# One launch of window attention, linear attention and a mixture of experts on eight cores: split bf16 products and split hidden layers replaced by fp32 products, with both LayerNorms' scalings moved to GpSimd

## The chip, the cores and the metric

The kernel runs on the eight cores of one Trainium2 chip, each with its own four images (32 in all) and a copy of all weights; no core waits for another. The metric is the device time in microseconds (us) of the slowest core. Each core has five engines that run side by side and meet at semaphores: PE (TensorE, matrix products into PSUM), DVE (VectorE), ACT (ScalarE), POOL (GpSimd) and SP, which here only issues DMAs. Every engine runs its own list of instructions in the order in which it is written, and an instruction that waits holds up all behind it.

## What is computed

An image has 16 x 16 tokens of 96 channels. The reference, cut to what matters:

```python
x = x + conv_attn(group_norm(x))       # 4 windows of 64 tokens, 12 heads of 8, softmax
t = t + linear_attn(layer_norm(t))     # per head k.T v times a Gaussian mask, no softmax
t = t + experts(layer_norm(t))
# experts:
probs = softmax(x @ gate_w + gate_b); masked = the best 2 of 4, renormalised
h = gelu(x @ w1[e] + b1[e]); y[e] = h @ w2[e] + b2[e]      # 96 -> 384 -> 96
out = sum over e of masked[e] * y[e]
```

## The kernel before, in words

All five lists are written out by hand, call by call, so a call's place in a list is its turn. An image is 256 tokens: two pairs of windows, 128 tokens each. Images 0 to 3 pass through the attention stages one after the other, staggered; the experts work on tiles of two images (512 tokens).

**First attention.** The GroupNorm's statistics pass through DVE, PE (`gmean`, L587; `gvar`, L591), DVE and POOL (a power of -1/2, L474) to `gn_apply` (L1364). Q and K (L597, L605) are each split into three bf16 parts by ACT (L1060, L1064) and DVE (L1371, L1376). SP writes the parts to DRAM and reads them back stacked (`spread`, `pack`), so that one bf16 product over 96 rows carries the six products of parts that an fp32 result needs. `scores_of` (L662, 12 products of 128 columns a pair) gives each token's scores; DVE takes the negated row maxima (L1384), splits them (L1393, L1395), PE transposes them (L673) and ACT puts them under the queries (L1095). `shifted_scores` (L687, 24 products of 64 columns a pair) gives the transposed scores less the maximum, ACT the exponential (L1103), `pv` (L701) the product with V, whose column of ones gives the sums. Then come copy, transpose, division (L1401, L1403), transpose back and the projection `y0` (L731).

**Second attention.** DVE adds the residual (L1409) and takes the LayerNorm's moments (L1414 to L1421), POOL takes the power (L479), DVE scales (`norm1`, L1428). PE transposes, multiplies by K and V weights (`kv`, L744), DVE and ACT make the features, PE sums them (L759), and three small products (L764, L769, `y1` L774) end it. The second LayerNorm follows the same road (L1452 to L1464, L484, `norm2` L1478).

**Experts.** For each chunk n of 128 hidden units (12 of them per tile, 24 in all), PE runs two products of 512 columns (`up`, L834, L835) and a quarter of a packed set of four with 32 rows each (L825). ACT takes the GELU twice (L1168, L1169), the second time rounded, DVE takes the rest of the rounding (L1568), and PE multiplies the two parts by the two parts of the second weight matrix in three products of 512 columns (`down`, L845 to L847). DVE scales and sums the experts (L1579, L1586); the weights of the mixture come through DRAM. POOL rounds the weights (L501, L510), between its powers. PE turns the sum back (L856) and DVE adds the residual (L1590).

**Filler.** `keep_busy` (L624) issues products of 256 bf16 columns whose result nobody reads, 188 in all, between the calls of the attention stages.

## Time and profile before

| what | us |
|---|---|
| time, median of 3 runs | 142.74 (141.62 to 143.84) |
| span of the profiled execution, slowest core (core 3) | 141.0 |
| fastest core of that execution (core 0) | 134.5 |
| PE busy, of it filler | 114.2, 32.0 |
| DVE, ACT, POOL busy | 93.7, 71.3, 41.4 |

For the profiled execution itself only the span is recorded, so the sums are made against the span of 141.0 us; the median of the runs lies 1.7 us above it. In the rows below, a start is counted from the span's beginning. A busy time of PE counts an instruction until its modelled end, so two that overlap are counted once; the distance from one start to the next is what PE can repeat.

### The profile page before, as it was taken

The numbers are of one execution on the slowest core, as the hardware profiler recorded it, in microseconds if no ns is written. First come the engines' busy times: TensorE is split into PE (matmuls) and PEld (weight loads), VectorE is DVE, ScalarE is ACT, GpSimd is POOL, SyncE is SP. The second block draws the span as 40 slices with busy tenths as digits, with TensorE's granted clock in tenths as the row PEclk, the third lists the DMA queues.
The fourth block names the chain that finished last, engine by engine and source line by source line (L and its number), as shares of the span: only waits on it lengthen the run. The fifth ranks groups of instructions, "written<-read, shape, count | busy, mean of one in ns | idle before, by whom it ended". The sixth has DMA issues, their size and how long they took to land.

```text
span 141.0 us, 2945 instructions; the slowest of 8 cores (134.5 to 141.0 us)
## 1 busy us (share of the span) xinstructions
PE 114.2 (81%) x1089; PEld 81.7 (58%) x1089; DVE 93.7 (66%) x271; ACT 71.3 (51%) x140; POOL 41.4 (29%) x70
## 2 busy tenths in 40 slices
PE   1119998399769996899959999988889998599951
PEld 0115676367556884588747768656566664476731
DVE  1877848173434289669349846868568997867991
ACT  3104025006616246444823684199998889078900
POOL 7670290060012039206404560026103255000000
PEclk9999999658965599599999999999999999779996
DMA  2701329913781511012640000062000000070011
GB/s 36 174 25 54 101 56 212 262 48 91 153 298 45 158 48 42 20 57 63 208 125 0 5 5 2 2 161 63 0 5 0 0 0 0 2 214 12 2 55 57
DMA packets 7552, 10.07 MB, mean 71 GB/s; under 512 B 689, under 2 KB 5938, under 8 KB 7346
## 3 DMA queue, kind: packets, MB, share of 16 engines
q1 hardware_dynamic: 7538, 9.89, 25.6%
q8 instruction: 8, 0.13, 0.4%
q14 instruction: 6, 0.05, 0.1%
HBM read 7.12 MB, written 2.77 MB: 70 GB/s over the span
## 4 chain that ended last, share of the span: by engine, by line
PE 47%; DVE 23%; issue 12%; ACT 11%; POOLq 3%; POOL 3%; DVEq 0%
PE ps L624 13%; ACT hidden L1168 4%; PE ps L701 3%; ACT hidden_part L1169 3%; POOLq L62 3%; PE ps L662 3%; PE ps L834 2%; DVE neg_max L1384 2%; PE ps L687 2%; PE ps L597 2%; PE ps L835 2%; PE ps L616 2%; DVE xh L1364 2%; PE ps L845 1%; PE ps L846 1%
## 5 line engine op out<-in xcount | busy, mean ns | idle before, releaser
L624 PE MATMUL ps<-ident_b 128*128 128x256 bf16 x188 | 32.0, 311 | 0.0
L624 PEld LDWEIGHTS ps<-ident_b 128*128 128x128 bf16 x188 | 19.3, 111 | 5.3 <-issue 0.5
L1168 ACT ACTIVATE hidden<-ps,params 128x512 f32<-128x512 f32 x24 | 16.6, 691 | 5.6 <-PE ps L847 4.3
L1568 DVE TENSOR_TENSOR hidden_part<-hidden,hidden_part 128x512 fp32r<-128x512 f32 x24 | 16.2, 690 | 2.7 <-ACT hidden_part L1169 2.6
L1169 ACT ACTIVATE hidden_part<-ps,params 128x512 fp32r<-128x512 f32 x24 | 16.5, 688 | 0.0
L1384 DVE TENSOR_REDUCE neg_max<-ps 128x12 f32<-128x768 f32 x8 | 7.6, 952 | 9.0 <-PE ps L662 9.0
L1095 ACT ACTIVATE q_packed<-ps 24x768 bf16<-24x768 bf16 x8 | 6.4, 803 | 10.4 <-PE ps L673 10.2
L1060 ACT ACTIVATE parts<-ps 96x256 bf16<-96x256 f32 x8 | 3.0, 377 | 15.5 <-PE ps L597 14.1
L834 PE MATMUL ps<-in_a,up_a 128*128 128x512 f32 x24 | 10.8, 448 | 0.0
L845 PE MATMUL ps<-hidden_part,down_part 128*96 128x512 f32 x24 | 10.5, 438 | 0.3 <-DVE hidden_part L1568 0.3
L662 PE MATMUL ps<-k_split,q_packed 96*64 96x128 bf16 x96 | 5.5, 267 | 6.4 <-issue 6.4
L846 PE MATMUL ps<-hidden_part,down_part 128*96 128x512 f32 x24 | 9.9, 413 | 0.0
L847 PE MATMUL ps<-hidden_part,down_part 128*96 128x512 f32 x24 | 9.9, 411 | 0.0
L835 PE MATMUL ps<-in_b,up_b 128*128 128x512 f32 x24 | 9.7, 405 | 0.0
L484 POOL TENSOR_TENSOR ln_rstd<-ln_var,minus_half 128x2 f32<-128x2 f32 x4 | 3.6, 906 | 18.4 <-DVE ln_var L1464 18.4
L1103 ACT ACTIVATE probs<-ps 128x768 f32<-128x768 f32 x8 | 6.5, 808 | 4.4 <-PE ps L687 4.4
L662 PEld LDWEIGHTS ps<-k_split,q_packed 96*64 96x64 bf16 x96 | 4.0, 137 | 8.0 <-issue 7.7
L479 POOL TENSOR_TENSOR ln_rstd<-ln_var,minus_half 128x2 f32<-128x2 f32 x4 | 2.8, 709 | 17.8 <-DVE ln_var L1421 17.8
L474 POOL TENSOR_TENSOR gn_rstd<-gn_var,minus_half 96x1 f32<-96x1 f32 x4 | 3.0, 744 | 16.2 <-DVE gn_var L1360 16.2
L834 PEld LDWEIGHTS ps<-in_a,up_a 128*128 128x128 f32 x24 | 4.8, 200 | 2.4 <-issue 1.5
L701 PE MATMUL ps<-probs,v_heads 128*32 128x64 f32 x192 | 6.0, 245 | 0.0
L597 PE MATMUL ps<-xh,wqkv 97*96 97x256 f32 x8 | 3.4, 520 | 3.1 <-DVE xh L1364 3.0
(171 smaller groups left out, 251.4 us busy)
## 6 DMA issues: line engine op xcount, KB each, us to landing
stage<-mix_dram SPq DMA_DIRECT2D x2, 768.0 KB, 5.1
parts_dram<-parts SPq DMA_DIRECT2D x8, 144.0 KB, 3.3
q_packed<-parts_dram SPq DMA_DIRECT2D x8, 144.0 KB
k_split<-parts_dram SPq DMA_DIRECT2D x8, 144.0 KB
parts_dram<-parts SPq DMA_DIRECT2D x8, 96.0 KB, 3.3
stage<-w_a SPq DMA_DIRECT2D x1, 768.0 KB, 8.8
stage<-w_b SPq DMA_DIRECT2D x1, 768.0 KB, 8.3
stage<-w_down SPq DMA_DIRECT2D x1, 576.0 KB, 6.1
```

Source lines behind the costliest of these rows:

```text
L624: pe.matmul(ps[:, bank, 0:FILL], ident_b[:, :], ident_b[:, :].unsqueeze(1).broadcast_to([128, FILL // 128, 128]), start=True, stop=True)
L662: last = pe.matmul(s_ps[w2 * T:(w2 + 1) * T, hp // 3, 2 * (hp % 3):2 * (hp % 3) + 2, :], q_packed[b % 2][0:KROWS, hp, at:at + T], k_split[ ...
L701: last = pe.matmul(o_ps[third * VW:(third + 1) * VW, r * N + w * T:r * N + (w + 1) * T], v_heads[b % 2][:, w, hp, :], probs[g % 2][:, hp, ...
L834: pe.matmul(up_bank(t, n), up_a[:, e, cols], in_a[t][:, :], start=False, stop=False)
L835: pe.matmul(up_bank(t, n), up_b[:, e, cols], in_b[t][:, :], start=False, stop=True).then_inc(up_ready, 1)
L845: pe.matmul(down_ps[e % 2], w[0], h[0][:, :], start=c == 0, stop=False)
L846: pe.matmul(down_ps[e % 2], w[1], h[0][:, :], start=False, stop=False)
L847: pe.matmul(down_ps[e % 2], w[0], h[1][:, :], start=False, stop=c == CH - 1).then_inc(down_done, 1)
L1168: act.activation(hidden[n % 4][:, :], up_bank(t, n), ACT.Gelu, bias=bias).then_inc(hidden_ready, 1)
L1169: act.activation(hidden_parts[n % 4][0][:, :], up_bank(t, n), ACT.Gelu, bias=bias)\
L1384: dve.tensor_reduce(neg_max[g % 2][:, :].rearrange("p (b h) -> p b h", b=2), s_ps, AX.X, ALU.max, negate=True).then_inc(neg_max_ready, 1)
L1568: dve.tensor_tensor(hidden_parts[n % 4][1][:, :], hidden[n % 4][:, :], hidden_parts[n % 4][0][:, :].bitcast(F32), ALU.subtract).then_inc(h ...
```

## The change

The same results are computed with other operations; the host's part is as before.

- Q and K stay fp32. One padded product each gives Q and K with heads in four groups of 32 rows; DVE multiplies K by a mask of heads (`mask_keys`), and the scores are fp32 products over 32 rows. The maxima are taken once per image (1536 columns), transposed, and added to Q by DVE (`shift_q`). No part of the attention goes through DRAM.
- V and its sums come out in token order, so `pv` has 18 columns and the copy and the first transpose behind it are gone. GroupNorm reads PSUM.
- The experts' hidden layer is not split: one GELU a chunk, and the fp32 hidden chunk is the stationary operand of four fp32 products of 96 columns (one for every 128 tokens). The result is in token order; DVE mixes it with one scalar per token, from PSUM, and the mixture weights no longer pass through DRAM, nor is there a transpose at the end. The biases of `w2` enter PSUM by one product per expert.
- The inputs of the experts' first products are moved between partitions by SP's DMAs (14 for each tile) rather than computed by extra transposes.
- `norm1` and `norm2` are on POOL. `norm2` writes 128 columns where DVE wrote 256.
- Filler is 52 products of 128 columns. All lists are in a new order.

The core of the diff:

```diff
-PRODUCTS = ((0, 0), (0, 1), (0, 2), (1, 0), (1, 1), (2, 0))
...
-def pack(b, s):
...
-    half = KROWS // 2
-    for odd in range(2):
-        rows = slice(odd * half, (odd + 1) * half)
-        dst = k_split[b % 2][rows, odd, :, :] if s else q_packed[b % 2][rows, :, :]
-        src = parts_dram[b, s, :, odd * HP * HD:(odd + 1) * HP * HD, :]
-        load(dst.rearrange("p h n -> p (h n)"), src.rearrange("a (d h) n -> a d (h n)", h=HP),
-             packed_loaded[b][s])
+def move_parts(b):
+    t, cols = b // BT, slice((b % BT) * N, (b % BT + 1) * N)
+    sp.wait_ge(in_a_ready, b + 1)
+    for r in range(4):
+        sp.dma_start(in_c[t][r * G3:(r + 1) * G3, cols].bitcast(F32), in_a[t][0:G3, cols].bitcast(F32))\
+            .then_inc(parts_moved[t], 16)
+    sp.dma_start(in_b[t][0:2 * G3, cols].bitcast(F32), in_a[t][G3:3 * G3, cols].bitcast(F32))\
+            .then_inc(parts_moved[t], 16)
+def move_rest(b):
+    t, cols = b // BT, slice((b % BT) * N, (b % BT + 1) * N)
+    sp.wait_ge(in_rest_ready, b + 1)
+    sp.dma_start(in_a[t][3 * G3:4 * G3, cols].bitcast(F32), in_rest[b][3 * G3:4 * G3, :].bitcast(F32))\
+            .then_inc(rest_moved[t], 16)
+    sp.dma_start(in_b[t][2 * G3:4 * G3, cols].bitcast(F32), in_rest[b][G3:3 * G3, :].bitcast(F32))\
+            .then_inc(rest_moved[t], 16)
...
+def norm1(b):
+    pool.wait_ge(ln1_rstd_ready, b + 1)
+    for p in range(NP):
+        last = pool.tensor_scalar(h1[b % 2][:, p, :], t1[b][:, p, :], ln1_mv[b][:, p, 0:1],
+                                 ln1_rstd[b][:, p:p + 1], ALU.subtract, ALU.mult)
+    last.then_inc(h1_ready, 1)
...
+def norm2(b):
+    pool.wait_ge(ln2_rstd_ready, b + 1)
+    for p in range(NP):
+        t = t2[:, b * NP + p, :]
+        thirds = bass.AP(tensor=t.tensor, offset=t.offset + G3,
+                         ap=[list(t.ap[0]), [G3, 2], [-G3, 2], [1, G3]])
+        last = pool.tensor_scalar(h2[b % 2][:, p, :, :, :], thirds, ln2_mv[b][:, p, 0:1], ln2_rstd[b][:, p:p + 1],
+                                 ALU.subtract, ALU.mult)
+    last.then_inc(h2_ready, 1)
...
-def keep_busy(bank, times):
-    for _ in range(times):
-        pe.matmul(ps[:, bank, 0:FILL], ident_b[:, :],
-                  ident_b[:, :].unsqueeze(1).broadcast_to([128, FILL // 128, 128]), start=True, stop=True)
+def keep_busy(bank, times):
+    for _ in range(times):
+        pe.matmul(ps[:, bank, 384:512], idle_w[:, :], idle_w[:, :], start=True, stop=True)
...
-    for hp in range(HP):
-        for w2 in range(2):
-            at = (2 * p + w2) * T
-            last = pe.matmul(s_ps[w2 * T:(w2 + 1) * T, hp // 3, 2 * (hp % 3):2 * (hp % 3) + 2, :],
-                             q_packed[b % 2][0:KROWS, hp, at:at + T],
-                             k_split[b % 2][0:KROWS, :, hp, at:at + T], start=True, stop=True)
+def scores_of(b):
+    pe.wait_ge(q_copied, b + 1)
+    pe.wait_ge(k_masked, b + 1)
+    pe.wait_ge(v_copied, b + 1)
+    if b:
+        pe.wait_ge(q_shifted, b)
+    for p in range(NP):
+        for w2 in range(2):
+            cols = slice((2 * p + w2) * T, (2 * p + w2 + 1) * T)
+            for g in range(GR):
+                rows = slice(32 * g, 32 * g + 32)
+                dst = ps[w2 * T:(w2 + 1) * T, g, 0:JH * NP * T].rearrange("p (j q s) -> p j q s", j=JH, s=T)
+                last = pe.matmul(dst[:, :, p, :], q_sb[b % 2][rows, cols], k_m[b % 2][rows, :, cols],
+                                 start=True, stop=True)
+    last.then_inc(scores_ready, 1)
...
-                last = pe.matmul(pT_ps[odd * T:(odd + 1) * T, hp // 3, at:at + T],
-                                 k_split[b % 2][:, odd, hp, tokens], q_packed[b % 2][:, hp, tokens],
-                                 start=True, stop=True)
+    for w2 in range(2):
+        cols = slice((2 * p + w2) * T, (2 * p + w2 + 1) * T)
+        for j in range(JH):
+            at = j * TP + w2 * T
+            for half in range(2):
+                for odd in range(2):
+                    rows = slice(64 * half + 32 * odd, 64 * half + 32 * odd + 32)
+                    last = pe.matmul(ps[odd * T:(odd + 1) * T, D_BANK + half, at:at + T],
+                                     k_m[b % 2][rows, j, cols], q_sb[b % 2][rows, cols], start=True, stop=True)
...
+def pv(b, p):
+    g = NP * b + p
+    pe.wait_ge(probs_ready, g + 1)
...
+        for w2 in range(2):
+            last = pe.matmul(o_ps(b)[w2 * T:(w2 + 1) * T, p, 2 * hp:2 * hp + 2, :].rearrange("p h d -> p (h d)"),
+                             probs[g % 2][:, hp, w2 * T:(w2 + 1) * T], v_bd[b % 2][:, 2 * p + w2, hp, :],
+                             start=True, stop=True)
+    last.then_inc(pv_done, 1)
...
-def down(t, n):
...
-    cols = slice(c * C, (c + 1) * C)
-    w, h = [part[:, e, cols] for part in down_parts], hidden_parts[n % 4]
-    pe.matmul(down_ps[e % 2], w[0], h[0][:, :], start=c == 0, stop=False)
-    pe.matmul(down_ps[e % 2], w[1], h[0][:, :], start=False, stop=False)
-    pe.matmul(down_ps[e % 2], w[0], h[1][:, :], start=False, stop=c == CH - 1).then_inc(down_done, 1)
+def down(t, n):
+    e, c = n // CH, n % CH
+    g, done = NE * t + e, NC * t + n
...
+    if c == 0:
+        if g >= 2:
+            pe.wait_ge(mixed, g - 1)
+        else:
+            pe.wait_ge(probs_ready, NP * NB)
+        pe.matmul(down_ps(g), pick[:, :], b2_parts[:, e:e + 1, :].broadcast_to([C, FP, C]),
+                  start=True, stop=False)
+    pe.wait_ge(hidden_ready, done + 1)
+    for q in range(FP):
+        last = pe.matmul(down_ps(g)[:, q, :], hidden[done % HIDDENS][:, q * TP:(q + 1) * TP],
+                         down_w[:, e, c * C:(c + 1) * C], start=False, stop=c == CH - 1 and q == FP - 1)
+    last.then_inc(down_done, 1)
...
-    act.activation(hidden[n % 4][:, :], up_bank(t, n), ACT.Gelu, bias=bias).then_inc(hidden_ready, 1)
-    act.activation(hidden_parts[n % 4][0][:, :], up_bank(t, n), ACT.Gelu, bias=bias)\
-        .then_inc(hidden_part1, 1)
+    act.activation(hidden[done % HIDDENS][:, :], up_ps(n), ACT.Gelu, bias=up_bias[:, n:n + 1])\
+        .then_inc(hidden_ready, 1)
...
-def hidden_rest(t, n):
-    done = NC * t + n
-    dve.wait_ge(hidden_part1, done + 1)
-    dve.wait_ge(hidden_ready, done + 1)
-    if done >= 4:
-        dve.wait_ge(down_done, done - 3)
-    dve.tensor_tensor(hidden_parts[n % 4][1][:, :], hidden[n % 4][:, :],
-                      hidden_parts[n % 4][0][:, :].bitcast(F32), ALU.subtract).then_inc(hidden_part2, 1)
-def norm1(b):
-    dve.wait_ge(ln1_rstd_ready, b + 1)
-    if b >= 2:
-        dve.wait_ge(h1T_ready, b - 1)
-    for p in range(NP):
-        last = dve.tensor_scalar(h1[b % 2][:, p, :], t1[b][:, p, :], ln1_mv[b][:, p, 0:1],
-                                 ln1_rstd[b][:, p:p + 1], ALU.subtract, ALU.mult)
-    last.then_inc(h1_ready, 1)
...
+def mask_keys(b):
+    dve.tensor_tensor(k_m[b % 2][:, :, :], k_ps.unsqueeze(1).broadcast_to([128, JH, N]),
+                      key_mask[:, :].unsqueeze(2).broadcast_to([128, JH, N]), ALU.mult).then_inc(k_masked, 1)
+def maxima(b):
+    spare = neg_max[b % 2][:, :, :].rearrange("p (g r) q -> p g (r q)", g=GR)
+    dve.tensor_reduce(spare[:, :, NP * JH * HD:NP * (JH * HD + JH)], s_ps, AX.X, ALU.max, negate=True)\
+        .then_inc(neg_max_ready, 1)
+def shift_q(b):
+    dve.wait_ge(maxT_ready, b + 1)
+    dve.tensor_tensor(q_sb[b % 2][:, :], q_sb[b % 2][:, :], maxT_ps, ALU.add).then_inc(q_shifted, 1)
+def mix(t, e):
+    for q in range(FP):
+        so_far = y_acc[t][:, q, :] if e else t2[:, t * FP + q, :]
+        last = dve.scalar_tensor_tensor(y_acc[t][:, q, :], down_ps(g)[:, q, :],
+                                        g_mix[:, t * FP + q, e:e + 1], so_far, ALU.mult, ALU.add)
+    last.then_inc(mixed, 1)
```

On PE, the first image from its Q to its first product with V. Before (`L662` are the scores, `L673` the transposed maxima, `L624` filler):

```order
L662 MATMUL ps<-k_split,q_packed 64x128 x12
L591 MATMUL ps<-gn_spread,group_mean 96x1
L616 MATMUL ps<-wqkv,xh 64x48 x8
L624 MATMUL ps<-ident_b 128x256 x5
L662 MATMUL ps<-k_split,q_packed 64x128 x12
L624 MATMUL ps<-ident_b 128x256
L673 MATMUL ps<-ident_b,neg_max_parts 24x128
L624 MATMUL ps<-ident_b 128x256 x3
L597 MATMUL ps<-xh,wqkv 96x256
L624 MATMUL ps<-ident_b 128x256 x7
```

And with the change (`L641`, `L651`, `L662` are Q, K and V, `L678` the scores of the whole image, `L687` the transposed maxima, `L702` the shifted scores of a pair, `L597` filler):

```order
L641 MATMUL ps<-xh,wq_pad 128x256
L651 MATMUL ps<-xh,wk_pad 128x256
L662 MATMUL ps<-wv_pad,xh 64x108 x8
L621 MATMUL ps<-ident,x_in 96x128 x2
L678 MATMUL ps<-k_m,q_sb 64x3x64 x16
L628 MATMUL ps<-gn_mv,deviation 96x1
L621 MATMUL ps<-ident,x_in 96x128 x2
L597 MATMUL ps<-idle_w 128x128 x8
L651 MATMUL ps<-xh,wk_pad 128x256
L687 MATMUL ps<-ident,neg_max 128x128 x2
L662 MATMUL ps<-wv_pad,xh 64x108 x8
```

The scores follow their own projections at once, and K, V and Q of the next image lie behind the first image's maxima.

On PE, in the experts of the second tile, before (two chunks):

```order
L845 MATMUL ps<-hidden_part_0,down_part 96x512
L846 MATMUL ps<-hidden_part_0,down_part 96x512
L847 MATMUL ps<-hidden_part_1,down_part 96x512
L825 MATMUL ps<-in_c,up_c 128x512 x4
L834 MATMUL ps<-in_a,up_a 128x512
L835 MATMUL ps<-in_b,up_b 128x512
```

And with the change, at the step from the first tile to the second (`L855` is `down`, `L851` the biases):

```order
L855 MATMUL ps<-down_w,hidden 128x96 x4
L820 MATMUL ps<-in_a,up_a 128x512 x4
L829 MATMUL ps<-in_c,up_c 128x512 x4
L835 MATMUL ps<-in_b,up_b 128x512 x2
L855 MATMUL ps<-down_w,hidden 128x96 x4
L851 MATMUL ps<-b_parts,pick 128x384
L855 MATMUL ps<-down_w,hidden 128x96 x4
L835 MATMUL ps<-in_b,up_b 128x512
```

Three products of 512 columns became four fp32 products of 96, and the first tile's last `down` is behind the second tile's first `up`.

On POOL, with the change, between the powers (`L487`, `L492`) and the rounding of weights (`L515` to `L533`):

```order
L487 TENSOR_TENSOR ln_rstd<-ln_var,minus_half 128x2
L498 TENSOR_SCALAR h_1<-t_1,ln_mv,ln_rstd 128x96 x2
L492 TENSOR_TENSOR ln_rstd<-ln_var,minus_half 128x2
L509 TENSOR_SCALAR h_0<-t,ln_mv,ln_rstd 128x128 x2
L515 CAST up_a<-stage_a 128x384 x2
L524 TENSOR_TENSOR up_b<-stage_b,up_b 64x384
L478 TENSOR_TENSOR in_rest<-h2T,in_a 128x256
L492 TENSOR_TENSOR ln_rstd<-ln_var,minus_half 128x2
L509 TENSOR_SCALAR h_1<-t,ln_mv,ln_rstd 128x128 x2
```

The scalings (`L498`, `L509`) stand right behind their powers, and the rest of the first image's expert input (`L478`) behind three pieces of weights.

## Rows read from the trace of the kernel before

**Rows 1.** The cores: span and mean granted clock of TensorE.

```profile
core 0: 134.5 us, clock 0.972
core 3: 141.0 us, clock 0.906
```

**Rows 2.** Busy by stretch: PE, PEld, DVE, ACT, POOL, then PEclk, DMA share, GB/s.

```profile
40.00:50.00 10.00, 10.00 (x104) 7.62 (x105) 4.67 (x12) 3.38 (x9) 1.41 (x3) 0.51 0.49 142
91.00:110.00 19.00, 16.91 (x92) 11.53 (x93) 13.39 (x43) 18.27 (x32) 5.42 (x5) 1.00 0.17 43
110.00:141.00 31.00, 24.26 (x108) 15.85 (x106) 23.93 (x51) 18.18 (x33) 4.15 (x2) 0.90 0.13 39
```

**Rows 3.** The chain that ended last, in order of time: start, us, what.

```profile
24.10 2.81 issue
26.91 0.85 PE ps L662 x12
```

**Rows 4.** The timeline's start: start, us, engine, line, operation.

```profile
2.46 0.42 SPq L354 DMA_DIRECT2D params<-w_params  x1
2.96 0.65 PE L582 MATMUL ps<-ident,x_in 128*96 128x128 f32 x2 [2.96 <-DMA x_in<-x]
8.42 2.12 DVE L1364 TENSOR_SCALAR xh<-xT,gn_mean,gn_rstd 96x256 f32<-96x256 f32 x1 [0.29 <-POOL gn_rstd L474]
```

**Rows 5.** DMA issues: KB each, us from issue to landing.

```profile
params<-w_params SPq DMA_DIRECT2D x1, 316.0 KB, 8.6
x_in<-x SPq DMA_DIRECT2D x1, 96.0 KB, 2.1
```

**Rows 6.** PE's timeline at full clock (the last row at half).

```profile
19.86 0.67 PE L616 MATMUL ps<-wqkv,xh 97*64 97x48 f32 x16
81.08 0.65 PE L701 MATMUL ps<-probs,v_heads 128*32 128x64 f32 x24
88.22 0.65 PE L731 MATMUL ps<-params,oT_sb 97*128 97x96 f32 x4
88.70 0.49 PE L624 MATMUL ps<-ident_b 128*128 128x256 bf16 x3
91.11 0.50 PE L825 MATMUL ps<-in_c,up_c 32*128 32x512 f32 x4 [0.15 <-issue]
128.01 0.50 PE L825 MATMUL ps<-in_c,up_c 32*128 32x512 f32 x4
128.44 0.50 PE L834 MATMUL ps<-in_a,up_a 128*128 128x512 f32 x1
129.25 0.39 PE L835 MATMUL ps<-in_b,up_b 128*128 128x512 f32 x1
129.48 0.39 PE L845 MATMUL ps<-hidden_part,down_part 128*96 128x512 f32 x1
48.11 1.01 PE L731 MATMUL ps<-params,oT_sb 97*128 97x96 f32 x4
```

**Rows 7.** Groups of DVE, ACT and POOL instructions: count, busy, mean ns, idle before.

```profile
L1384 DVE TENSOR_REDUCE neg_max<-ps 128x12 f32<-128x768 f32 x8 | 7.6, 952 | 9.0 <-PE ps L662 9.0
L1371 DVE TENSOR_TENSOR rest<-ps,parts 96x256 f32<-96x256 f32 x8 | 3.3, 415 | 3.7 <-ACT parts L1060 3.6
L1428 DVE TENSOR_SCALAR h<-t,ln_mv,ln_rstd 128x96 f32<-128x96 f32 x8 | 2.6, 371 | 0.0
L1168 ACT ACTIVATE hidden<-ps,params 128x512 f32<-128x512 f32 x24 | 16.6, 691 | 5.6 <-PE ps L847 4.3 <-PE ps L835 1.1
L1103 ACT ACTIVATE probs<-ps 128x768 f32<-128x768 f32 x8 | 6.5, 808 | 4.4 <-PE ps L687 4.4
L510 POOL TENSOR_TENSOR down_part<-stage,down_part 128x288 fp32r<-128x288 f32 x4 | 3.1, 795 | 0.0
L517 POOL TENSOR_TENSOR g_exp<-euler,g_shift 128x16 f32<-128x16 f32 x1 | 3.9, 3881 | 4.2 <-DVE g_shift L1518 4.2
```

**Rows 8.** The end of the timeline.

```profile
138.13 0.56 DVE L1590 TENSOR_TENSOR out_sb<-ps,t 128x384 f32<-128x384 f32 x1 [0.64 <-PE ps L856]
```

1918 lines of the change are left out of this document (867 added, 1051 removed).

## The prediction

> **What bounds the kernel now.** I read the cores first [rows 1]: they run from 134.5 to 141.0 us, and the longer a core takes, the lower its mean granted clock (0.972 against 0.906). Then busy time by stretch [rows 2], then the chain of waits [rows 3], and single rows for prices [rows 4 to 8]. The first expert products run at 91.1 us [rows 6]. From 91 to 110 us ACT is the bound (18.3 of 19 us, two GELUs a chunk), after it PE and DVE are each busy about 24 of 31 us. Before 91 us no engine is short of time: of PE's work 32 us are filler, and the chain goes over the images' round trips: the first scores wait 2.8 us for parts from DRAM and start only at 26.9 [rows 3]. So the first 91 us are latency, the last 50 are work.
>
> The sum is made against the span of 141.0 us; the median of the runs is 1.7 us higher.
>
> **Start, to the first scores: 12.7 us (26.9 before).** x arrives as before at 2.96, and the statistics come no later [rows 4]. The GroupNorm chain loses its copy to SBUF and two small DVE steps, and `gn_apply` took 2.12 us at its first call, beside POOL's clearing of tiles that are now gone, against 0.42 for another DVE pass over 256 columns [rows 4, 7]. I put xh at 8.1, Q at 9.3, K and V at 11.6 at half clock. ACT's list holds `bias_rows` ahead of `copy_q(0)`; it waits for params, issued at 2.46 and landing 8.6 us later, at 11.1, with as many bytes ahead of them as before [rows 4, 5]. Three short copies, then those of Q and V: 12.7. The wait hides behind V.
>
> **The attention front, to the last exponential: 40 us, ends at 52.5.** Prices first.
> - fp32 columns: eight products of 48 columns took 0.67 us, 0.084 each, so 0.45 for 256 columns [rows 6]. Q and K: 0.9. V, 8 times 108 columns: 1.1 to 1.5.
> - Scores, 16 products of 192 columns over 32 rows: one after another 16 x 0.33 = 5.3. Four products of 32 rows in separate row groups took 0.43 from start to next start, where four products over all rows take 4 x 0.23 = 0.92 [rows 6]. With four in flight it is 1.3, with the measured factor 2.1 it is 2.5. I take 1.5, as the fixed part of the 0.43 is paid once here.
> - Shifted scores, a pair: 24 products of 64 columns. `pv` of before, 12 products of 64 fp32 columns in three column groups, took 0.65 [rows 6]; with four groups twice as many take 1.0, one after another 2.7. I take 1.0.
> - `pv` now: 12 products of 18 columns a pair, 0.7 by the same row.
> - DVE: the reduction over 768 columns takes 0.95, a product over 256 takes 0.42 [rows 7]; the difference is 1.04 ns a column. The reduction over 1536 columns then costs 1.75, the masking of K (768) 0.95. Before, one image had 1.9 us of maxima plus splits; now 1.75 without splits.
>
> One image's own chain is: scores 1.5, maxima 1.8, K of the next image and the transposed maximum 0.9, `shift_q` 0.45, shifted scores 1.2, exponential 0.8 [rows 7], the same again 2.0, `pv` 0.9, division 0.7 (two passes over PSUM at the slope above): 10.2 us. Each step holds its price and 0.1 to 0.2 for the hand-over. The next image cannot project before these maxima are out (same banks) nor score before `shift_q`, so images overlap only in their second halves; what they save there is spent on the second attention of images 0 and 1, which stands between (2.9 us of PE and 4 of DVE an image). I walked the lists with these prices and got scores at 12.7, 19.4, 31.5 and 40.5, and the last exponential at 52.5: 10 us an image. As a check, in this stretch DVE has 35 us and PE 40 us of work (some 3 of them filler), so neither is dense, but neither has much room either.
>
> **To the first expert product: 3.5 us, at 56.** The second image's input is rounded at about 51.2; SP issues five DMAs for the parts (0.4 us each, as the 0.42 of the params issue), then two for the rest, and such a DMA lands about 2.1 us after it is issued [rows 4, 5]: 51.2 + 2.0 + 0.8 + 2.0 = 56. POOL's queue ahead of `rest_in(1)`, pieces of at most 0.8 each [rows 7], ends just before.
>
> **The experts: 43.9 us of PE.** Of one chunk, `up` costs as before 0.23 + 0.23 + 0.43/4 = 0.57 [rows 6]. `down` was 3 x 0.23 = 0.69. Now it is eight records (two for each fp32 product) with 128 stationary and 96 moving columns. The row of just this shape is `y0`: four records in 0.48 us from start to next start (88.22 to 88.70), 0.12 each [rows 6], so 0.96 a chunk. By columns alone it would be 4 x 0.168 = 0.67; the difference is the load of a new stationary operand for every record. The low end is 24 x 0.67 = 16.1, the high end 24 x 0.96 = 23.0; I take the row of the same shape.
>
> The Trainium skill (TensorE: Matmul & The Clock Gate, section LDWEIGHTS) gives such a load as its columns over 1.2, 107 ns for 128, whatever the rows. By that rule `down` would be 24 x 8 x 0.107 = 20.5 us; it speaks against the change in the same way as the row.
>
> So PE has 24 x 0.57 + 23.0 + 1.3 (biases) = 38.0, and images 2 and 3: 24 records each of the second attention and the gate at 0.12, 5.8 us. Together 43.8, and I keep 43.9 from the walk. That is more PE work a chunk than before, 1.53 against 1.26. It replaces ACT's two GELUs (2 x 0.69) and DVE's 0.69 a chunk by one GELU: ACT has 16.6 us of GELUs and some 8 of copies and tables, DVE about 20, both hidden. If PE were ever faster, ACT would be next, far off.
>
> **Stalls in the experts: 2.5 us.** The first GELU waits for its table behind the features of image 2, about 1 us. At the step to the second tile `up_c_of(1, 0)` stands ahead of the last `down` and waits for `move_parts(3)`, whose five DMAs SP issues behind `move_rest(3)`: rounding 0.8, rest 0.8, issues 2.8, landing 2.0 = 6.4 us behind the last transpose, covered by 5.5 of PE work; and other small waits. The second gate's power on POOL (3.9 us [rows 7]) is covered by 10 us of products.
>
> **POOL's scalings.** On DVE two of `norm1` cost 2 x 0.37 [rows 7], all in line. POOL's price isn't shown: the bounds are 0.27 (its subtraction over 288 columns, 0.795, scaled to 96) and 0.8 (that row unscaled, if the fixed part rules) [rows 7]. I take 0.4, so the road is as long as before, since the hand-over from POOL to DVE falls away, and DVE is freed of about 8 us. The high end costs 0.8 us for each LayerNorm, of which some four are waited for: +3.
>
> The Trainium skill (GPSIMD Engine Reference, section 3.1) measures GpSimd 1.96 times slower than VectorE in an elementwise addition. Taken for these passes it would make 0.73 of 0.37 and add 2.6 us in place of nothing.
>
> **End: 3.1 us.** Last half mixed 0.7, then as before from DVE's end (138.69) to the span's end, 2.3 [rows 8].
>
> **Clock: 3 us.** All this is at full clock, save the start. The slowest core of before lost 6.5 us to the fastest [rows 1]; with less filler and a shorter run I take half.
>
> 56 + 43.9 + 2.5 + 3.1 + 3 = 108.5 for the span, 32.5 less than before: 35 gained ahead of the experts, half a microsecond in them (91.1 to the last pass took 47.6, now 47.1), and 3 set aside for the clock. With 1.7 for the median: **110 us**.
>
> **The rivals.** (Less than 2% is what a measurement cannot tell from no change, about 3 us.)
> 1. *As summed*: 103 to 117. Chance 0.62.
> 2. *The row groups don't run side by side.* Scores 5.3 and shifted scores 2.7 a pair: 3.8 + 3.4 us more for each image, 29 in all, some 10 of it in PE's room: 128. For it: nothing in this trace has K of 32 rows in fp32. Against it: the 0.43 us of four 32-row products. With the factor 2.1 in both, 118 to 122. Chance 0.14.
> 3. *Queues in order.* POOL's powers and scalings stand behind weight pieces, SP's moves behind each other, ACT's copies behind waits. Each late hand-over of 1 us stops PE, and it happens some ten times: 120. For it: before, PE had 7 us idle of 31 in the same stage [rows 2]. Chance 0.12.
> 4. *PE loads weights behind the stream*, 0.67 a chunk: 7 us less, 103; with a denser front, 98. Chance 0.08.
> 5. *The clock stays at its lower level.* Filler is cut from 32 us to 3, and core 3 had 0.51, the level of 1.2 GHz, from 40 to 50 us with PE busy all the time [rows 2]. There the four records of `y0` span 1.01 us instead of 0.65 [rows 6], 0.12 more for each step, so `down` rises by 192 x 0.12 = 23, `up` doubles (+13.7) and the front gains some 20: 110 + 57 = 167. It decides (slower than 145.6) once about two thirds of the span are at the low level. Against it: in the experts PE works without a gap, and that is where before shows 0.90 to 1.00. Chance 0.02.
> 6. *It does nothing*, for instance all gain of the front lost again to waits for DMA moves: 141. Chance 0.02.
>
> What I forecast is case 1. The range leaves out the tails of 2, 4 and 5: **101 to 123**. Faster by over 2%: 0.96; within 2%: 0.02; slower: 0.02.
>
> **What would show it.** First scores at 12 to 14 us; four images' scores about 10 us apart; scores of an image 1.3 to 2.5 us, of a pair's shifted scores about 1; first `up` at 54 to 58; `down` 0.9 to 1.0 us a chunk with PE busy over nine tenths; ACT under 0.7 busy in the experts; POOL's scaling 0.3 to 0.5 us. It is wrong if the front's period is 13 us or more (then DVE's 1.75 us and the bank waits add up), if `down` streams at 0.67, or if POOL's scalings take 0.8 or more.

## The result, and the profile after

The changed kernel takes **130.1 us** (median of 4 runs, 129.6 to 130.7), the kernel before 143.3 beside it. The ratio is 0.911, 95% interval 0.903 to 0.920. I had forecast 110, with a range of 101 to 123: the sign was right, but three fifths of the forecast gain of 32.7 us did not come, and the time lies outside the range. Times here are medians of all runs of a kernel, ratios are taken from its undisturbed runs alone, and where no ratio stands too few of those were left.

The page of the changed kernel, its slowest core (core 2): span, engines, and the span in 40 slices of 3.2 us.

```profile
span 129.0 us, 3096 instructions; the slowest of 8 cores (116.0 to 129.0 us)
PE 116.6 (90%) x1272; PEld 97.4 (75%) x1272; DVE 50.4 (39%) x179; ACT 44.3 (34%) x90; POOL 41.0 (32%) x81
PE   3899999999999999989994799999996399999991
PEclk9999999999999999999599559999999755699999
```

PE is busy 90% of the span, DVE 39%: the kernel is now one long stream on TensorE. Two things don't fit. The cores run one program on data of the same size, yet end 13 us apart. And PEclk shows nines through the first 60 us, so the front seems to run at full clock. Mean granted clocks don't sort the cores either, as they did before [rows 1]: core 2 has 0.921 and core 1, 12 us shorter, 0.912.

The durations tell what the clock column does not. TensorE has two levels, 1.2 and 2.4 GHz; below, the step up to the higher one is called the rise, a step back the fall. These are rows of TensorE's timeline: start, duration, line, operation. First core 2, the slowest.

```profile
10.11 1.71 PE L662 MATMUL ps<-wv_pad,xh 97*64 97x108 f32 x16
17.67 1.71 PE L662 MATMUL ps<-wv_pad,xh 97*64 97x108 f32 x16
37.55 1.71 PE L662 MATMUL ps<-wv_pad,xh 97*64 97x108 f32 x16
46.45 1.71 PE L662 MATMUL ps<-wv_pad,xh 97*64 97x108 f32 x16
54.45 0.91 PE L678 MATMUL ps<-k_m,q_sb 32*64 32x192 f32 x32
```

Then core 1 of the same execution.

```profile
9.84 1.71 PE L662 MATMUL ps<-wv_pad,xh 97*64 97x108 f32 x16
17.41 1.71 PE L662 MATMUL ps<-wv_pad,xh 97*64 97x108 f32 x16
32.21 0.96 PE L662 MATMUL ps<-wv_pad,xh 97*64 97x108 f32 x16
37.73 0.96 PE L662 MATMUL ps<-wv_pad,xh 97*64 97x108 f32 x16 [0.50 <-DVE neg_max L1381]
```

V of an image, sixteen records of the same shape, takes 1.71 us or 0.96, nothing between. On core 1 the step from one to the other comes at about 27 us, on cores 0 and 5 between 31 and 34, on the other five at 51. Every other product changes at the same moment (the 48 records of shifted scores from 1.56 to 0.93). So TensorE of core 2 sits at its lower level, 1.2 GHz, from 10 to 51 us, while it is busy 40.6 of these 41 us, and it rises at another time on each core. The first expert product comes at 61.8 us on core 1 and at 71.7 on core 2: ten of the twelve microseconds between them are this.

The other loss is the step to the second tile. TensorE on core 2:

```profile
71.69 1.22 PE L820 MATMUL ps<-in_a,up_a 128*128 128x512 f32 x2 [2.14 <-DMA in_b<-in_rest]
99.95 1.20 PE L820 MATMUL ps<-in_a,up_a 128*128 128x512 f32 x4 [1.22 <-DMA in_b<-in_rest]
103.10 0.80 PE L829 MATMUL ps<-in_c,up_c 32*128 32x512 f32 x4 [1.95 <-DMA in_b<-in_a]
```

SyncE's queue in the same stretch (start, time of the issues, line):

```profile
92.86 2.42 SPq L370 DMA_DIRECT2D in_c<-in_a  x4
95.32 0.59 SPq L372 DMA_DIRECT2D in_b<-in_a  x1
95.96 0.59 SPq L378 DMA_DIRECT2D in_a<-in_rest  x1
96.59 0.59 SPq L380 DMA_DIRECT2D in_b<-in_rest  x1
97.23 0.59 SPq L378 DMA_DIRECT2D in_a<-in_rest  x1
97.87 0.59 SPq L380 DMA_DIRECT2D in_b<-in_rest  x1
98.51 2.49 SPq L370 DMA_DIRECT2D in_c<-in_a  x4
101.04 0.59 SPq L372 DMA_DIRECT2D in_b<-in_a  x1
```

Fourteen issues of 0.6 us each, back to back, 8.8 us in one queue; I had taken 0.4 each, as the issue of params cost [rows 4]. TensorE waits 1.2 and 1.95 us for them, and behind the waits it works at the lower level again (granted clock 0.63 from 99 to 110 us; from the first of eight `down` records to the next operation it is 1.56 us there and 0.81 to 0.89 elsewhere).

Last, groups of the page: line, engine, operation, count, then busy, mean ns, idle before.

```profile
L1381 DVE TENSOR_REDUCE neg_max<-ps 128x24 f32<-128x1536 f32 x4 | 7.0, 1754 | 3.1 <-PE ps L678 3.1
L498 POOL TENSOR_SCALAR h<-t,ln_mv,ln_rstd 128x96 f32<-128x96 f32 x8 | 5.5, 692 | 0.4
L509 POOL TENSOR_SCALAR h<-t,ln_mv,ln_rstd 128x128 f32<-128x128 f32 x8 | 6.3, 798 | 0.4
```

The reduction is as forecast (1.75). The scalings take 0.69 and 0.80 us on GpSimd, not 0.4.

So the theory to test: **(A)** TensorE stays at 1.2 GHz until 27 to 51 us, what the program gives it to do early decides when it rises, and the slowest of eight cores sets the time; **(B)** the moves are held by one queue's issues, and a wait for them can cost the clock as well. Rivals: **(C)** the scalings on GpSimd, **(D)** the filler multiplies zeros, which counts for nothing, **(E)** the filler is ballast and the clock is given by something else.

### The profile page after: what moved, and what is told of

The parts are those of the page before. It is cut to its first block, busy times and chain, and to the rows that moved or that the text cites. A ratio compares the mean times of both kernels' runs of the same rounds, so it can differ in the third digit from the quotient of the medians.

```text
span 129.0 us, 3096 instructions; the slowest of 8 cores (116.0 to 129.0 us)
## 1 busy us (share of the span) xinstructions
PE 116.6 (90%) x1272; PEld 97.4 (75%) x1272; DVE 50.4 (39%) x179; ACT 44.3 (34%) x90; POOL 41.0 (32%) x81
## 3 DMA queue, kind: packets, MB, share of 16 engines
q1 hardware_dynamic: 3376, 4.65, 13.9%
## 4 chain that ended last, share of the span: by engine, by line
PE 77%; SPq 9%; DMA 6%; DVE 2%; ACT 2%; issue 1%; DVEq 0%
PE ps L855 12%; PE ps L702 7%; PE ps L835 6%; SPq L370 6%; PE ps L719 5%; PE ps L662 5%; PE ps L820 5%; PE ps L678 4%; PE ps L763 3%; PE ps L651 3%; PE ps L748 3%; PE ps L641 3%; PE ps L829 3%; DMA x_in<-x 2%; PE ps L597 2%; PE ps L870 2%
## 5 line engine op out<-in xcount | busy, mean ns | idle before, releaser
L855 PEld LDWEIGHTS ps<-down_w,hidden 128*128 128x128 f32 x168 | 24.0, 212 | 0.8
L855 PE MATMUL ps<-down_w,hidden 128*128 128x96 f32 x168 | 24.2, 293 | 0.0
L1194 ACT ACTIVATE hidden<-ps,params 128x512 f32<-128x512 f32 x24 | 15.4, 684 | 22.3 <-PE ps L835 22.1
L702 PEld LDWEIGHTS ps<-q_sb,k_m 32*64 32x64 f32 x384 | 9.6, 187 | 2.4 <-issue 1.8
L702 PE MATMUL ps<-q_sb,k_m 32*64 32x64 f32 x384 | 10.5, 278 | 0.0
L487 POOL TENSOR_TENSOR ln_rstd<-ln_var,minus_half 128x2 f32<-128x2 f32 x4 | 2.9, 719 | 23.0 <-DVE ln_var L1410 23.0
L719 PE MATMUL ps<-v_bd,probs 128*64 128x18 f32 x192 | 8.6, 242 | 0.2 <-ACT probs L1139 0.2
L719 PEld LDWEIGHTS ps<-v_bd,probs 128*64 128x64 f32 x192 | 8.4, 182 | 0.4 <-issue 0.3
L597 PE MATMUL ps<-idle_w 128*128 128x128 bf16 x52 | 6.7, 287 | 2.2 <-DVE idle_w L1281 2.2
L1381 DVE TENSOR_REDUCE neg_max<-ps 128x24 f32<-128x1536 f32 x4 | 7.0, 1754 | 3.1 <-PE ps L678 3.1
L492 POOL TENSOR_TENSOR ln_rstd<-ln_var,minus_half 128x2 f32<-128x2 f32 x4 | 2.9, 720 | 13.9 <-DVE ln_var L1437 13.9
L597 PEld LDWEIGHTS ps<-idle_w 128*128 128x128 bf16 x52 | 5.4, 139 | 2.4 <-DVE idle_w L1281 2.2
L482 POOL TENSOR_TENSOR gn_rstd<-gn_var,minus_half 96x1 f32<-96x1 f32 x4 | 2.2, 559 | 15.4 <-DVE gn_var L1357 15.4
L662 PE MATMUL ps<-wv_pad,xh 97*64 97x108 f32 x64 | 6.8, 394 | 0.0
L662 PEld LDWEIGHTS ps<-wv_pad,xh 97*64 97x64 f32 x64 | 5.5, 224 | 1.3 <-issue 1.2
L509 POOL TENSOR_SCALAR h<-t,ln_mv,ln_rstd 128x128 f32<-128x128 f32 x8 | 6.3, 798 | 0.4
```

The source lines that it names most:

```text
L509: last = pool.tensor_scalar(h2[b % 2][:, p, :, :, :], thirds, ln2_mv[b][:, p, 0:1], ln2_rstd[b][:, p:p + 1], ALU.subtract, ALU.mult)
L597: pe.matmul(ps[:, bank, 384:512], idle_w[:, :], idle_w[:, :], start=True, stop=True)
L662: last = pe.matmul(v_ps[odd * T:(odd + 1) * T, w, :], xh[b][:, w * T:(w + 1) * T], wv_pad[:, odd, :, :, :].rearrange("p h a d -> p (h a d) ...
L702: last = pe.matmul(ps[odd * T:(odd + 1) * T, D_BANK + half, at:at + T], k_m[b % 2][rows, j, cols], q_sb[b % 2][rows, cols], start=True, st ...
L719: last = pe.matmul(o_ps(b)[w2 * T:(w2 + 1) * T, p, 2 * hp:2 * hp + 2, :].rearrange("p h d -> p (h d)"), probs[g % 2][:, hp, w2 * T:(w2 + 1 ...
L855: last = pe.matmul(down_ps(g)[:, q, :], hidden[done % HIDDENS][:, q * TP:(q + 1) * TP], down_w[:, e, c * C:(c + 1) * C], start=False, stop ...
```

## The experiments

Each kernel ran beside the kernel before on the same chip; the edits are made to the changed kernel unless the text says otherwise.

**No filler at all** (every `busy_shifted` and `busy_max` call taken out of TensorE's list).

> All 52 filler products (128x128, 6.7 us of TensorE's time) are left out, nothing else. Theory (TensorE stays at its lower level for the first 27 to 51 us, and what it does in that time decides when it rises): the rise comes no earlier, so V of all four images takes 1.7 us and the first expert product comes at 72 us or later on most cores; 130 to 140 us. Rival (the filler is only ballast that stands in the way, TensorE's level is given by something else): each product left out is time won on the path, 124 to 128 us.

Measured: 129.6 us, ratio to before 0.899 (0.891 to 0.907). Neither came. The rise spread over the cores as before (28 us on cores 0, 4 and 6, 51 on core 7). The 52 filler products of the changed kernel win nothing that shows in the time, and cost nothing.

**Ones instead of zeros.**

```diff
-                dve.memset(idle_w[:, :], 0.0).then_inc(idle_set, 1)
+                dve.memset(idle_w[:, :], 1.0).then_inc(idle_set, 1)
```

> The filler multiplies ones by ones instead of zeros by zeros; same number and place. Theory (when TensorE rises depends on how much work it has, not on the values): 129 to 131 us as before. Rival (zeros draw no activity, non-zero filler does): the rise comes before 20 us on every core, 114 to 120 us.

Measured: 127.5 us, 0.884 (0.867 to 0.901). Three cores rose at 16 us, the other five at 28 to 37. That is between the two. The interval ends just short of the changed kernel's (0.903 to 0.920) and meets that of the kernel without filler, and since two cores rose at 16 us also with the changed kernel's own filler of zeros (in the run with moves from two engines, below), this alone decides nothing. The kernel with 28 products of zeros and the one with four edits, below, say more.

**More filler early.** The tile of zeros is set first (VectorE's `clear_pads`, not in the cut), 48 instead of 27 filler products stand ahead of Q of image 0, and 18 instead of 8 behind the last transposition of x.

```diff
-            busy_shifted(0, 8)
+            busy_shifted(0, 20)
             x_transpose(0)
...
             x_transpose(3)
-            busy_shifted(0, 8)
+            busy_shifted(0, 18)
```

> The filler's zeros are set first of all on VectorE, the filler ahead of and between the first products goes from 27 to 48 products, and the 8 behind the fourth image's transposition become 18; group statistics of image 0 and 1 trade two places. Theory (the early work of TensorE decides when it rises): TensorE rises before 20 us on every core, V of image 1 takes 0.96 us, first expert product at 58 to 62 us on every core, 114 to 120 us, and the spread between cores falls below 5 us. Rival (the filler of zeros does not count, or the level is given by something else): same rise at 27 to 51 us, 130 to 133 us.

Measured: 124.2 us, 0.850 (0.837 to 0.864). All eight cores have V of image 0 at 0.96 us. Five of them reach the experts at 56.0 to 56.7 us, where the prediction had put them. The other three fall back and get there at 62 to 66. The fall can be seen as it happens; core 0, TensorE's timeline:

```profile
16.94 0.53 PE L678 MATMUL ps<-k_m,q_sb 32*64 32x192 f32 x3
18.96 0.74 PE L678 MATMUL ps<-k_m,q_sb 32*64 32x192 f32 x23 [1.49 <-issue]
19.55 1.48 PE L702 MATMUL ps<-q_sb,k_m 32*64 32x64 f32 x46
```

In the middle of one block of scores TensorE has nothing to do for 1.49 us and waits for nothing recorded; then the shifted scores take 1.48 instead of 0.93 us. Seven of the eight cores show such a gap there, 0.39 to 1.49 us, and the two with 1.1 us or more fell, as did core 6 with 0.55 and a second gap of 0.86. It stands right behind the end of the weights' transfer, and the page counts ten packets of instructions in a DMA queue of their own, in this kernel as in the changed one. How long a gap is does not settle the fall: core 2 had 0.82 us there and kept its level.

**The same, and w_a loaded later.**

```diff
             load_b()
+            sp.wait_ge(xh_ready, 3)
             load_a()
```

> The kernel with the early filler (124.2 us), and the 768 KB of w_a are loaded only once the third image's scaled rows are ready. Theory (the 0.4 to 1.5 us in which TensorE waits for nothing recorded, at 17 to 19 us, is its instructions coming late behind the weights' transfer, and the longest of these gaps drop its level): the gap goes or falls under 0.4 us, no core falls between 16 and 24 us, the first expert product comes at 56 to 57 us on all eight: 112 to 117 us. Rival (the gap is of the program): same gap, 122 to 125 us.

Measured: 116.6 us (124.2 without the later load, on another chip). The gap in these scores is gone on all eight cores, and no core falls between 16 and 24 us; the scores of image 1 run through in one piece:

```profile
16.89 0.91 PE L679 MATMUL ps<-k_m,q_sb 32*64 32x192 f32 x32
17.59 0.90 PE L703 MATMUL ps<-q_sb,k_m 32*64 32x64 f32 x48
```

Seven cores start the experts at 54.7 to 56.3 us (core 3, which rose later, at 59.7). That the missing thing was the program's own instructions is argued, not shown; that the gap goes when these 768 KB come later is shown.

**Early filler, and more of it from 42 to 56 us** (38 products there instead of 13; w_a as in the changed kernel).

> The kernel with the early filler (124.2 us), and 25 more filler products between 42 and 56 us (21 ahead of and 13 to 38 in all where there were 13). Theory (TensorE falls at 46 us, since what it does from 40 us on are products with few columns and short waits): with the filler it stays up on most cores, the last two shifted products take 0.93 instead of 1.56 us and the expert products until 66 us 0.6 to 0.9 instead of 1.2 to 1.6: first expert product 2 to 3 us earlier in spite of 1.5 us of filler, 4 to 8 us in all on the cores that had kept their level before, 116 to 121 us. Rival (filler there is only in the way): 1 to 2 us slower, 125 to 127 us.

Measured: 122.2 us; the single runs went from 117.5 to 127.9. On cores 0 and 1 the granted clock stays at 1.00 from 40 to 55 us, where in the kernel without this filler core 2 had 0.50, and the last shifted scores take 0.93 instead of 1.56. Others fell all the same. It helps some cores and is no cure; whether it wins time is not shown.

**Which half of the early filler?** Only the start (48 products, then 8):

> Half of the early filler: zeros set first on VectorE and 48 instead of 27 filler products ahead of the first projection, but 8 and not 18 behind the fourth transposition. Theory (the amount of filler in the first 7 us makes TensorE rise ahead of image 0's projections): V of image 0 takes 0.96 us on most cores, as with both halves (7 of 8 cores), 122 to 126 us. Rival (the 18 later ones did it): the rise comes at 27 to 51 us, 128 to 131 us.

Measured: 127.4 us; single runs from 121.8 to 130.8, cores from 105 to 129. Three of the profiled cores held the rise; core 5 had it and lost it in a wait of 1.85 us for the copy of V; four rose at 28 to 35 us. Only the products behind the last transposition, one number changed:

```diff
             x_transpose(3)
-            busy_shifted(0, 8)
+            busy_shifted(0, 28)
```

> The other half: 28 instead of 8 filler products behind the fourth transposition (2.1 us more of them at the lower level), the start as in the changed kernel. Theory (a denser stretch at 15 us lifts TensorE there, where the kernel before had its own): V of image 1, at 18 to 20 us, takes 0.96 us on most cores and the first expert product comes at 60 to 62 us, 120 to 125 us. Rival (only the very first microseconds count, or the later filler is only in the way): rise at 27 to 51 us, 130 to 133 us.

Measured: **117.6 us**, 0.815 (0.806 to 0.823), all four runs within 1.7 us. All eight cores have V of image 1 at 0.96 us. Core 2, and core 4's block of filler:

```profile
14.58 3.19 PE L597 MATMUL ps<-idle_w 128*128 128x128 bf16 x28
17.56 0.83 PE L651 MATMUL ps<-xh,wk_pad 97*128 97x256 f32 x2
18.55 0.96 PE L662 MATMUL ps<-wv_pad,xh 97*64 97x108 f32 x16
14.23 1.73 PE L597 MATMUL ps<-idle_w 128*128 128x128 bf16 x28
```

On seven cores the block begins at the lower level and takes 2.5 to 3.2 us; core 4 had risen just before it, and there it takes 1.73.

Twenty products more, 2 us of TensorE's time, and the kernel is 12.5 us faster. This is the strongest evidence for (A), against (E), and, since these are products of zeros, against (D). Whether it is the place of the block, its length or its density that counts was not separated.

**Does the kernel before need its filler?** (`range(times)` became `range(0)` in before's `keep_busy`; all waits kept.)

> The kernel before with its filler products left out and all their waits kept. Theory (its filler, 32 us of TensorE's time, is what holds TensorE up): TensorE is at the lower level for most of the front, 150 to 165 us. Rival (its work alone holds the level as well): 140 to 144 us, or faster, since 188 products are gone.

Measured: 148.4 us, 1.028 (1.016 to 1.040). Both numbers were wrong. The clock did what the theory says. Q of image 1 and of image 2 (before's line 597; 0.67 and 0.89 us with the filler) on core 0:

```profile
18.78 1.14 PE L597 MATMUL ps<-xh,wqkv 97*96 97x256 f32 x2 [2.13 <-issue]
31.02 1.14 PE L597 MATMUL ps<-xh,wqkv 97*96 97x256 f32 x2 [0.31 <-DVE xh L1364]
```

Q of image 3 still takes 1.06 us on all eight cores, at 51 to 54 us, and on core 7 the granted clock is 0.50 from 40 to 60 us. But the time grew by 4 us only. That is a net: the run also leaves out 188 products, 32 us of TensorE's time, and how much of them lay on the path was not measured. The reading that fits: in the kernel before TensorE waits for round trips through DRAM, so a slow TensorE hides in them; the change took those waits away, and with them the cover. It is argued from this one run, not shown.

**The moves from two engines.** The part moves of image 3 are issued by ScalarE, behind its last GELU of the first tile.

```diff
-            move_parts(3)
...
             gelu(0, 11)
+            move_parts_act(3)
```

> The five part moves of image 3 are issued by ScalarE, behind its gelu(0, 11), instead of by SyncE behind the nine of images 2 and 3. Theory (the second tile's moves are held by 14 issues of 0.6 us in one queue): the last move lands some 3 us earlier, the wait of TensorE ahead of the tile's first up_c product (1.95 us) goes, the one ahead of its first up_a product (1.2 us) stays, and TensorE's fall behind it may go: the stage from the first expert product is 2 to 5 us shorter, 125 to 128 us in all. Rival (the moves are bound by the transfers or by the data): nothing, 130 us.

Measured: 125.7 us, 0.861 (0.842 to 0.880). Core 4, the queues of ScalarE and SyncE and the wait of TensorE:

```profile
79.06 2.52 ACTq L1187 DMA_DIRECT2D in_c<-in_a  x4
81.61 0.62 ACTq L1189 DMA_DIRECT2D in_b<-in_a  x1
81.92 0.61 SPq L380 DMA_DIRECT2D in_b<-in_rest  x1
84.01 1.19 PE L819 MATMUL ps<-in_a,up_a 128*128 128x512 f32 x4 [1.23 <-DMA in_b<-in_rest]
```

The wait ahead of `up_c` is gone on all eight cores, as (B) says; that ahead of `up_a` stays, 1.1 to 1.3 us. On this core the products behind it run at the full level (eight `down` records span 1.03 us in the timeline; 1.85 in the changed kernel on core 2), and so they do on three others; four cores fell. So a wait of this length can cost the level and need not. Some of the 4 us is luck of the rise: two cores rose at 16 us in this run with the changed kernel's own filler. Fewer issues instead of a second queue, one transfer for the four copies, was planned too and gave no time; that remedy is untested.

**Scalings back on VectorE.**

> Both scalings go back from GpSimd to VectorE (16 instructions), each a few calls behind its moments in VectorE's order; all else as in the changed kernel. Theory (the scalings on GpSimd cost 0.69 and 0.80 us each, some 0.3 to 0.4 more than VectorE needs, but most of it lies beside TensorE's slow work): per core at the same rise of TensorE 0 to 2 us, so 127 to 131 us. Rival (GpSimd's scalings are where the missing 20 us went): 112 to 118 us.

Measured: 129.9 us, 0.902 (0.891 to 0.913), the same as with GpSimd. (C) is out, at the lower level.

**Four edits together** (early filler, w_a late, filler from 42 us, moves from two engines).

> The four edits at once: early filler, w_a loaded late, more filler between 42 and 56 us, image 3's parts issued by ScalarE. Theory (each takes away its own part of the slow clock or of the queue): first expert product at 55 to 56 us on most cores, stage from there to the end 50 us, 107 to 112 us. Rival (the edits win the same time, the slowest of eight cores still sets it): 113 to 117 us, as with the first two alone (116.6).

Measured: 116.1 us, 0.802 (0.798 to 0.807): the rival. Two of eight cores missed the early rise (V of image 0 at 1.71 us) and reached the experts at 62.6 and 63.1 us against 56.2 to 59.0 on the rest; the slowest sets the time. With the scalings on VectorE as well:

> The kernel with the four edits, and both scalings on VectorE again. Theory (at full clock the chain through moments, scaling and transposition is nearer to the end, so GpSimd's 0.69 and 0.80 us show more than at the slow clock, yet other work covers most): 0 to 2 us faster than with the four edits alone. Rival (VectorE is the fuller engine in the front and its maxima get later by the scalings): 1 to 3 us slower than with the four edits alone.

Measured: 114.5 us, 0.798 (0.793 to 0.802), an interval that meets the one before. With ones in the filler:

> The kernel with the four edits, and the filler multiplies ones instead of zeros. Theory (how much TensorE does decides its level, not the values; the 2.6 us that ones won alone lie within what the cores spread): within 1.5 us of the four edits alone. Rival (non-zero values count for more): all eight cores rise before 10 us and hold, the spread between cores falls to 2 us, 2 to 4 us faster than with the four edits alone.

Measured: 114.6 us, within 1.5 us, and one core still rose late: as the theory had it. With the 28 products of zeros above, (D) falls; a small effect of the values is not excluded. With the rest moves earlier in SyncE's list:

```diff
-            move_parts(2)
+            move_parts(2, (0, 1))
             move_rest(2)
             move_rest(3)
+            move_parts(2, (2, 3), False)
```

> The kernel with the four edits, and SyncE issues the rest of images 2 and 3 behind the first three part moves of image 2, the other two part moves last. Theory (the tile's first up_a product waits for the rest moves, 1.2 us, the first up_c product has about a microsecond in hand): that wait falls to under 0.3 us, 0.5 to 1.5 us faster than with the four edits alone. Rival (GpSimd delivers the rest too late for the place to matter, or the part moves become the last): no difference.

Measured: **111.9 us**, 0.785 (0.780 to 0.789): 4.2 us less by the medians, 2.5 by the ratios, where I had expected 0.5 to 1.5. TensorE at the step, core 2, without this edit (first two rows) and with it:

```profile
84.48 2.07 PE L820 MATMUL ps<-in_a,up_a 128*128 128x512 f32 x4 [1.24 <-DMA in_b<-in_rest]
86.48 0.80 PE L829 MATMUL ps<-in_c,up_c 32*128 32x512 f32 x4
80.59 1.20 PE L822 MATMUL ps<-in_a,up_a 128*128 128x512 f32 x4
81.73 0.51 PE L831 MATMUL ps<-in_c,up_c 32*128 32x512 f32 x4
```

The wait of 1.1 to 1.2 us is gone on all eight cores, and so is the fall behind it: without this edit five of eight cores had a granted clock under 0.9 somewhere from 85 to 95 us, the other three kept theirs through the same wait; with it none fell there. Taking away a wait of a microsecond won two and a half to four here. Then the scalings again:

> The fastest kernel so far (four edits and the other order of the moves, 111.9 us), with both scalings on VectorE. Theory (as the four edits with and without it: 116.1 and 114.5 us, whose intervals meet): within 1.5 us of 111.9. Rival (a full microsecond for each pair of images is to be had): 108 to 110 us.

Measured: 113.0 us, 0.782 (0.774 to 0.790), no difference that shows. Where the clock and the moves are mended the scalings still don't matter.

**The last two.** 28 instead of 18 products behind the transposition, in the 111.9 us kernel:

> The fastest kernel so far (four edits and the other order of the moves, 111.9 us) with 28 instead of 18 filler products behind the fourth transposition. Theory (a core that misses the rise at the start gets it at 16 us with 28): no core is later than 19 us, the spread of the cores stays, 110 to 113 us, since the ten products cost 0.6 us where the clock is up. Rival (what remains is the fall at 40 to 45 us, which these do not touch): 112 to 113 us.

Measured: 115.2 us, 0.801 (0.794 to 0.808): slower than either theory. One core of the profiled run missed the early rise again; it rose by 19 us, as expected, but its V of image 1 came at 19.6 us where the others had it at 13.9 to 15.4, and it ended 2.8 us behind the next. Why the other runs were slower too stays open. And the two edits that had worked each time, alone: 28 products behind the last transposition, and the moves as in the 111.9 us kernel; start, w_a and late filler as in the changed kernel.

> The changed kernel with two edits alone: 28 instead of 8 filler products behind the fourth transposition (117.6 us by itself), and the moves of the second tile issued from two engines with the rest moves earlier. Theory (the two add: 12.5 us from the first, and of the moves 3 to 5 us, as 130.1 to 125.7 and 116.1 to 111.9 showed): 112 to 115 us. Rival (the moves only won where the clock fell behind their waits on a core that was late anyway): 116 to 118 us.

Measured: **110.8 us**, 0.772 (0.765 to 0.779), four runs from 109.7 to 111.2. This is the fastest kernel here, 22.8% under the kernel before and, by the two ratios, 15% under the changed one. Its cores:

```profile
core 4: 108.0 us, clock 0.963
core 5: 105.1 us, clock 0.995
die 0 (median of its cores): 107.5 us, clock 0.952
die 1 (median of its cores): 107.7 us, clock 0.958
```

Seven cores end within 0.9 us of each other. The step to the second tile has no wait left, core 4:

```profile
85.17 1.20 PE L821 MATMUL ps<-in_a,up_a 128*128 128x512 f32 x4
86.31 0.51 PE L830 MATMUL ps<-in_c,up_c 32*128 32x512 f32 x4
86.74 0.73 PE L836 MATMUL ps<-in_b,up_b 128*128 128x512 f32 x2
```

Taken alone, these two edits win more than the four with the same order of the moves; why is open. What remains is the fall from 45 us on: on six cores the granted clock is 0.66 to 0.74 from 45 to 50 us and 0.56 to 0.76 from 55 to 65, and there is a wait of 2.3 us for the first tile's moves (core 4, `up_a` at 58.17).

## Why the prediction was wrong, by its own steps

| us | predicted | after, core 2 | after, core 1 | two edits, core 5 |
|---|---|---|---|---|
| first scores | 12.7 | 12.5 | 12.3 | 13.0 |
| to the first expert product | 43.3 | 59.2 | 49.5 | 45.0 |
| from there to the end | 49.5 | 57.3 | 54.8 | 47.1 |
| clock, set aside | 3 | - | - | - |
| span | 108.5 | 129.0 | 116.6 | 105.1 |

**The step that failed: "Clock: 3 us."** I took half of what the slowest core of before lost to its fastest [rows 1], and wrote "all this is at full clock, save the start". TensorE was at its lower level for the first 51 us on core 2. Against the core that held its level, its front is 14 us longer (59.2 to 45.0), and the stage behind it 10 (57.3 to 47.1), by clock and moves together. The rival for this, number 5, had the mechanism but the wrong place and chance: I asked for two thirds of the span at the low level before it would count as a case, priced the whole at 167, and gave it 0.02. A partial case, the front alone, for which I had even written "the front gains some 20", was worth a chance of its own; its 110 + 20 is the time that came, though by luck in the sum, since of what went missing 14 us lay in the front and 10 behind it. I argued that TensorE without a gap keeps its level; the front had no gap on core 2, and kept the low one. Nor did I ask what before's dense filler ahead of 18.7 us, where its Q goes from 1.17 to 0.77 us, was there for (core 3 of before):

```profile
10.59 1.17 PE L597 MATMUL ps<-xh,wqkv 97*96 97x256 f32 x2 [3.04 <-DVE xh L1364]
16.43 2.51 PE L624 MATMUL ps<-ident_b 128*128 128x256 bf16 x11
18.73 0.77 PE L597 MATMUL ps<-xh,wqkv 97*96 97x256 f32 x2
```

The slowest of eight cores, each with its own time of the rise, made it worse: the median core span in all runs of the changed kernel is 122.7 us, the largest 129.0.

**Start, first scores.** Right to 0.4 us on the cores of the table. Params landed after 4.9 us and not 8.6, so the wait that I had hidden behind V was not there.

**The front, 40 us at full clock.** The mechanism and the size hold where the clock does: 45.0 us to the first expert product against 43.3, with the first 5 of them at the lower level; 44 to 46 on the held cores of the kernel with early filler and late w_a. Scores of an image take 0.91 us where I had 1.5 (a sixth of one after another: the row groups do run side by side, rival 2 is out), shifted scores 0.9 a pair (1.0). The steps from one image's scores to the next, forecast at 6.7, 12.1 and 9.0 us, are 6.5, 11.2 and 9.0 on core 0 of the kernel with early filler and late w_a. On core 2 of the changed kernel the products took 1.7 times as long, and the steps 10.1, 19.6 and 12.2. That is 14 us on average, so my sign for being wrong, a period of 13 or more, was met, but by the clock and not by VectorE or the banks.

**To the first expert product, 3.5 us.** SyncE's issue was mis-sized: 0.6 us, not 0.4, so seven took 4.5 us (from 65.7 to 70.2) instead of 2.8. The landing was right (2.1). TensorE stood 2.1 us for it.

**The experts, 43.9 us.** `down` was mis-sized on the safe side: at full clock eight records take 0.81 to 0.97 us to the next operation's start, most of them 0.81, where I had 0.96; on core 5 of the kernel with two edits that makes 20.1 us in all and not 23.0. The estimate by the Trainium skill (TensorE: Matmul & The Clock Gate, section LDWEIGHTS) had been 20.5; the trace agrees with it within a few per cent, with 0.105 us a record on average on that core. VectorE and ScalarE stayed hidden, as said (50.4 and 44.3 busy of 129).

**Stalls, 2.5 us.** 3.2 us of waits at the second tile, for the reason given (the moves in one queue), but on this core they are paid again by the clock behind them (granted clock 0.63 over 11 us). Rival 3 (queues in order, 0.12) is therefore part of the cause: taking it away won 6.8 us by the medians and 6.1 by the ratios (117.6 to 110.8), the early rise 12.5 (130.1 to 117.6).

**POOL's scalings.** Mis-sized, 0.69 and 0.80 us against 0.4, at the high end. I had bounded that end at +3 us; it cost nothing that three pairs of kernels could show (130.1 and 129.9, 116.1 and 114.5, 111.9 and 113.0). My sign for being wrong, 0.8 or more, was all but met by the second scaling (0.798) and meant nothing for the time. The estimate by the factor of 1.96 in the Trainium skill (GPSIMD Engine Reference, section 3.1) was the better duration (0.73 against 0.69 measured, 1.87 times VectorE's 0.37) and the worse time (2.6 us more, which no pair shows).

**End and outside the span.** 3.1 and 1.7 us, both as measured (3.1 from the start of the last mixing to the span's end, and 1.7).

## What to carry to other kernels

When a change takes the waits out of a kernel, ask what the waits had hidden: before, half the clock in the front cost 4 us net of the filler left out with it; after, 12.5 and more. Read TensorE's level from the durations of one shape that comes again and again, core by core, and give "the low level in this stage alone" a case of its own in every forecast. A filler block is worth trying at one dense place ahead of the long stretch, before any spread of small ones, and a wait of a microsecond in a dense stream is to be priced with a chance of a fall behind it.
